# Unread matmuls in the waits, another order of the prologue and of the turns, and routed rows filled once per expert

## The diff under test

Matmuls whose result nobody reads (`keep_busy`, 128x128 by 128 columns, float32) are put ahead of six waits: 11 before the first scores; 8, 18, 1 and 7 before the four finishing steps of the last batch; 36 before the first tile. In the prologue the query projection goes before the first key projection, `q_stack` is cleared before the first inverse deviation, and the load of the last 16 batches of x and that of batch 2's context start later. In the loop the turns move from chunks 0, 7 and 11 to 4, 8 and 12, with the last of them alone waiting for the odd rows; some norms and queries of batch 1 move by one chunk. The fills per batch go: each expert's segment gets 256 rows more, and once, after the next to last batch's rank, 256 rows from the segment's end so far are filled. Only the last batch's sends wait for these fills.

```diff
-    TURN_AT = [0, 7, 11]
+    TURN_AT = [4, 8, 12]
+    THIRD_AT = 3
-    NORM_AT = [[5, 9, 15], [1, 4, 8, 11]]
-    QUERY_AT = [[6, 10, 17], [2, 5, 10, 13]]
+    NORM_AT = [[5, 9, 15], [2, 5, 9, 12]]
+    QUERY_AT = [[6, 10, 17], [3, 6, 11, 14]]
+    SPARE = 2 * P
+    SEG = CAP + SPARE
+    WAITS = {"first scores": 11, "project": 8, "tokens": 18, "gate": 1, "rank": 7, "first tile": 36}
...
 # sync
-            def fill_rows(b):
-
-                if later(b):
-                    sp.wait_ge(rows_filled, 16 * b)
-                sp.dma_start(expert_rows[0:E * CAP, :].rearrange("(e r) c -> r e c", e=E)[bass.ds(b * SQ, SQ)],
-                             fill[0:SQ, :].unsqueeze(1).broadcast_to([SQ, E, ROW])).then_inc(rows_filled, 16)
-
...
             for k in range(1, KSTEPS):
                 stack_third(0, 0, k)
+            sp.dma_start(x_all[:, X_PARTS[2], :], x[X_PARTS[2]].rearrange("b q d -> q b d")).then_inc(x_loaded[2], 16)
             spread_queries(1)
             sp.wait_ge(fill_step, 2)
-            fill_rows(0)
...
                     load_over(b + 2, p)
-                fill_rows(b + 1)
                 stack_keys(1 - p, b + 1)
...
+            sp.wait_ge(ends_ready, 1)
+            for e in range(E):
+                end = sp.value_load(row_ends[0:1, e:e + 1], min_val=0, max_val=E * SEG - SPARE)
+                sp.dma_start(expert_rows[bass.ds(end, SPARE), :].rearrange("(r n) c -> r n c", n=SPARE // P),
+                             fill[:].unsqueeze(1).broadcast_to([P, SPARE // P, ROW])).then_inc(rows_filled, 16)
...
 # gpsimd
-            invert_deviations(0)
             for p in range(2):
                 nc.gpsimd.memset(q_stack[p][:].bitcast(F32), 0.0).then_inc(q_stack_cleared, 1)
+            invert_deviations(0)
...
-                pool.wait_ge(rows_filled, 16 * (f + 1))
+                if isinstance(f, int) and f == B - 1:
+                    pool.wait_ge(rows_filled, 16 * E)
...
 # tensor
+            def keep_busy(into, times):
+
+                for _ in range(times):
+                    nc.tensor.matmul(into, w_turned[:, WO, :], w_turned[:, WV, :], start=True, stop=True)
+
...
             pe.wait_ge(w_turned_ready, 1)
+            pe.wait_ge(ctxT_ready, 2)
...
-            first_key(0)
             pe.wait_ge(xT_ready, 1)
             project_q(scores[:, 1, :]).then_inc(q_in_psum, 1)
+            first_key(0)
...
             pe.wait_ge(q_kept, 1)
+            keep_busy(scores[:, 3, 0:P], WAITS["first scores"])
             pe.wait_ge(q_stacked, QD)
...
+            pe.wait_ge(exp_ready, CHUNKS * B)
             for n, (name, k) in enumerate(FINISH):
+                keep_busy(scores[:, 0, 0:P], WAITS[name])
                 into_scratch(name, k, None, None, B - 1, scratch_use(B - 1, len(FINISH) + n),
...
+            keep_busy(scores[:, 0, 0:P], WAITS["first tile"])
             all_emptied(pe, B - 1, 2 * len(FINISH))
...
 # scalar
-            act.dma_start(x_all[:, X_PARTS[2], :], x[X_PARTS[2]].rearrange("b q d -> q b d")).then_inc(x_loaded[2], 16)
             def attend(b, p):
-                if not (isinstance(b, int) and b + 2 >= B):
+                if later(b) and not (isinstance(b, int) and b + 2 >= B):
...
                     nc.scalar.activation(probs_of(c), score_banks(c), ACT.Exp, scale=SCALE).then_inc(exp_ready, 1)
+                    if not later(b) and c == THIRD_AT:
+                        load_blocks(2, 0)
...
 # vector
                 if k == 0:
                     dve.wait_ge(ctx_loaded[1 - p], 16 * (i + 1 + p))
+                if k == KSTEPS - 1:
                     dve.wait_ge(ctx_over_loaded[1 - p], 16 * (OVER * (i + p) + 1))
...
+                if isinstance(f, int) and f == B - 2:
+                    dve.wait_ge(scratch_emptied[bank], use + 1)
+                    nc.vector.tensor_copy(row_ends[:], base[0:1, :]).then_inc(ends_ready, 1)
```

More of the change, by code:

```diff
@@ L99, in xattn_moe @@
     NT = (TOP * B * SQ + E * (P - 1)) // P
-    assert (NT - 1) % NB == 0 and CAP % P == 0
+    assert (NT - 1) % NB == 0 and SEG % P == 0 and SPARE >= SQ + P - 1
     assert sum(UNITS) == TILES * GROUPS and 2 * RING_UNITS == TILES * GROUPS
@@ L306, in xattn_moe @@
         unused = sb("unused", [1, E])
+        row_ends = sb("row_ends", [1, E], I32)
         table = sb("table", [1, 2, NT], I32)
@@ L318, in xattn_moe @@
                  q_and_ctx[0:SQ, 0:E * F].rearrange("q (b d) -> q b d", b=B)]
-        expert_rows = nc.dram_tensor("expert_rows", [E * CAP + P, ROW], F32, kind="Internal").ap()
+        expert_rows = nc.dram_tensor("expert_rows", [E * SEG + P, ROW], F32, kind="Internal").ap()
         outputs = nc.dram_tensor("expert_outputs", [TOP * B * SQ, D], F32, kind="Internal").ap()
@@ L401, in xattn_moe @@
         fill_step = sem("fill_step")
+        ends_ready = sem("ends_ready")
         rows_filled = sem("rows_filled")
@@ L545, in _ @@
                 stack_third(0, 0, k)
+            sp.dma_start(x_all[:, X_PARTS[2], :], x[X_PARTS[2]].rearrange("b q d -> q b d")).then_inc(x_loaded[2], 16)
             spread_queries(1)
             sp.wait_ge(fill_step, 2)
-            sp.dma_start(expert_rows[E * CAP:E * CAP + P, :], fill[:]).then_inc(spare_rows_filled, 16)
-            fill_rows(0)
+            sp.dma_start(expert_rows[E * SEG:E * SEG + P, :], fill[:]).then_inc(spare_rows_filled, 16)
             def during(b, p):
@@ L587, in load_tile @@
                     sp.wait_ge(y_ready, t - NB + 1)
-                row = sp.value_load(table[0:1, 1, bass.ds(t, 1)], min_val=0, max_val=E * CAP)
+                row = sp.value_load(table[0:1, 1, bass.ds(t, 1)], min_val=0, max_val=E * SEG)
                 sp.dma_start(tile_in[n], expert_rows[bass.ds(row, P), :]).then_inc(tile_loaded[n], 16)
@@ L656, in _ @@
             nc.gpsimd.iota(expert_ids_i[:], pattern=[[1, E]], base=0, channel_multiplier=0).then_inc(ids_step, 1)
-            nc.gpsimd.iota(base_i[:], pattern=[[CAP, E]], base=0, channel_multiplier=0).then_inc(ids_step, 1)
+            nc.gpsimd.iota(base_i[:], pattern=[[SEG, E]], base=0, channel_multiplier=0).then_inc(ids_step, 1)
             nc.gpsimd.iota(home_i[:], pattern=[[B * SQ, TOP]], base=0, channel_multiplier=1).then_inc(ids_step, 1)
@@ L699, in route @@
                     nc.gpsimd.indirect_dma_start(
-                        out=expert_rows[0:E * CAP, :], out_offset=bass.IndirectOffsetOnAxis(ap=row_atu[:, k:k + 1], axis=0),
+                        out=expert_rows[0:E * SEG, :], out_offset=bass.IndirectOffsetOnAxis(ap=row_atu[:, k:k + 1], axis=0),
                         in_=rows[:, k, :], in_offset=None).then_inc(rows_sent, 16)
@@ L1043, in _ @@
                     first_stack()
-            act.dma_start(x_all[:, X_PARTS[2], :], x[X_PARTS[2]].rearrange("b q d -> q b d")).then_inc(x_loaded[2], 16)
             def attend(b, p):
-                if not (isinstance(b, int) and b + 2 >= B):
+                if later(b) and not (isinstance(b, int) and b + 2 >= B):
                     if later(b, 2):
                         act.wait_ge(ctxT_ready, turns_before(b) + KSTEPS)
-                    elif b == 1:
+                    else:
                         act.wait_ge(scratch_filled, scratch_step(0, FIRST_STEPS[0].index(("turn", KSTEPS - 1))) + 1)
@@ L1368, in _ @@
             chain(nc.vector.tensor_copy(tiles_of[:], tiles_s[:]))
-            nc.vector.tensor_scalar(unused[:], tiles_of[:], -1.0, float(CAP // P), ALU.mult, ALU.add
+            nc.vector.tensor_scalar(unused[:], tiles_of[:], -1.0, float(SEG // P), ALU.mult, ALU.add
                                     ).then_inc(table_step, 1)
@@ L1387, in _ @@
             chain(nc.vector.tensor_tensor(tile_row, tile_no[:], tile_skipped, ALU.add))
-            nc.vector.tensor_scalar(table[:, 1, :], tile_row, float(P), float(E * CAP), ALU.mult, ALU.min
+            nc.vector.tensor_scalar(table[:, 1, :], tile_row, float(P), float(E * SEG), ALU.mult, ALU.min
                                     ).then_inc(table_ready, 1)
```

## The computation

```python
# x (32, 100, 128), ctx (32, 1444, 128); 16 heads of 8; 8 experts, top 2, F = 512; all float32
def xattn(Q, K, V, mask, W_q, W_k, W_v, W_o):
    q, k, v = heads(Q @ W_q.T), heads(K @ W_k.T), heads(V @ W_v.T)
    scores = clip(einsum('bhqd,bhkd->bhqk', q, k) / sqrt(8), -50, 50)
    p = exp(scores) * mask                       # mask over the query rows
    return merge(einsum('bhqk,bhkd->bhqd', p / sum(p), v)) @ W_o.T
def moe(x, gate_w, w1, w2):
    top_k_probs, top_k_idx = top_k(softmax(x @ gate_w), 2)
    comb = one_hot weights of the two experts, normalised to sum 1
    return sum over experts of comb * (gelu(x @ w1[e]) @ w2[e])
x = x + xattn(layernorm(x), ctx, ctx, mask, ...)
x = x + moe(layernorm(x), ...)
```

## The kernel as it stood

| | us |
| --- | --- |
| median of 3 timed runs (lowest, highest) | 1031.52 (1030.87, 1040.49) |
| time of the profiled execution | 1029.2 |
| its span | 1027.4 |
| TensorE matmul busy (share of the span) | 953.8 (93%) |
| VectorE, ScalarE, GpSimd busy | 808.5, 716.0, 340.0 |
| TensorE busy in 100 to 850 us, of 750 | 747.55 |
| TensorE matmul busy in 870 to 880 us (granted clock 0.58) | 1.71 |
| last rank matmul (L810) begins | 876.22 |
| first turn of a tile (L930) begins, after 8.74 idle | 885.45 |
| fills of `expert_rows` | 32 of 406.2 KB, of 172.70 MB moved in all |

### One profiled run, no edit

The page is one execution under the profiler, slowest core; times in us unless marked ns, Lnnn a source line. Parts: engine busy times, 40 slices in busy tenths (PEclk is TensorE's granted clock), DMA queues, the critical chain, the costliest instruction groups (busy, mean ns, idle before and its releaser), DMA issues.

```text
span 1027.4 us, 31365 instructions
## 1 busy us (share of the span) xinstructions
PE 953.8 (93%) x9974; PEld 695.5 (68%) x9975; DVE 808.5 (79%) x2140; ACT 716.0 (70%) x941; POOL 340.0 (33%) x422
## 2 busy tenths in 40 slices
PE   3799999999999999999999999999999996599980
PEld 2566666666666666666666666666666773599980
DVE  5477888888888888888888888888888985444433
ACT  2577878787878787878787878787878774244430
POOL 3182322222222222222222222222222234255554
PEclk9699999999999999999999999999999999699995
DMA  6755666666666666666666666666666663122216
GB/s 182 182 150 173 186 189 188 186 188 189 186 188 186 189 187 189 186 189 188 187 186 189 186 189 186 189 186 187 189 188 186 184 229 86 41 66 67 66 43 191
DMA packets 312438, 172.70 MB, mean 168 GB/s; under 512 B 205274, under 2 KB 260518, under 8 KB 312406
## 3 DMA queue, kind: packets, MB, share of 16 engines
q1 hardware_dynamic: 131898, 142.19, 42.4%
q10 hardware_dynamic: 175612, 23.48, 14.5%
q0 software_dynamic: 4896, 6.63, 2.1%
HBM read 36.83 MB, written 22.08 MB: 57 GB/s over the span
## 4 chain that ended last, share of the span: by engine, by line
PE 88%; DMA 2%; ACT 2%; issue 2%; SPq 2%; DVE 1%; POOL 1%; ACTq 1%; POOLq 0%; DVEq 0%
PE scores L816 32%; PE o_sum L828 28%; PE scratch L747 7%; PE scratch L756 7%; PE scores L940 5%; PE scores L951 5%; ACT probs L1058 2%; SPq L604 1%; DMA q_stack<-q_rep 1%; ACTq L979 1%; PE scratch L794 1%; DMA x_all<-in_x_dram 1%; PE scratch L751 0%; DMA q_and_ctx<-expert_outputs 0%; POOL rows L688 0%
## 5 line engine op out<-in xcount | busy, mean ns | idle before, releaser
L1058 ACT ACTIVATE probs<-scores 128x800 f32<-128x800 f32 (+1 forms) x640 | 603.8, 973 | 152.2 <-PE scores L816 139.8
L816 PE MATMUL scores<-q_stack,k_stack 128*128 128x400 f32 x1536 | 412.9, 385 | 15.2 <-DMA q_stack<-q_rep 9.2
L1214 DVE TENSOR_SCALAR probs<-probs 128x800 f32<-128x800 f32 (+1 forms) x640 | 402.4, 661 | 16.9 <-ACT probs L1058 11.8
L816 PEld LDWEIGHTS scores<-q_stack,k_stack 128*128 128x128 f32 x1536 | 250.8, 190 | 140.8 <-ACT probs L1058 84.1
L828 PE MATMUL o_sum<-probs,v_both 128*17 128x200 f32 x6144 | 304.0, 335 | 0.0
L828 PEld LDWEIGHTS o_sum<-probs,v_both 128*17 128x17 f32 x6144 | 158.4, 97 | 109.3 <-issue 39.9
L699 POOL DMA_INDIRECT expert_rows<-rows,row_atu x64 | 71.9, 1124 | 322.0 <-DVE row_atu L1301 290.2
L756 PE MATMUL scratch<-w_turned,ctxT 128*128 128x128 f32 x768 | 101.0, 275 | 0.0
L756 PEld LDWEIGHTS scratch<-w_turned,ctxT 128*128 128x128 f32 x768 | 99.7, 191 | 0.7 <-issue 0.3
L747 PE MATMUL scratch<-ctxT,w_turned 128*128 128x512 f32 x186 | 85.3, 567 | 0.0
L1154 DVE COPY v_both<-scratch 128x512 f32<-128x512 f32 x93 | 63.7, 685 | 20.4 <-PE scratch L756 20.4
(11 more groups left out here) (148 smaller groups left out, 665.7 us busy)
## 6 DMA issues: line engine op xcount, KB each, us to landing
k_stack<-k_hi SPq DMA_DIRECT2D x192, 256.0 KB, 3.5
k_stack<-k_lo SPq DMA_DIRECT2D x192, 256.0 KB, 4.8
expert_rows<-fill SPq DMA_DIRECT2D x32, 406.2 KB
q_and_ctx<-in_ctx_dram ACTq DMA_DIRECT2D x15, 720.0 KB
ctx_nat<-in_ctx_dram ACTq DMA_DIRECT2D x15, 720.0 KB
q_rep<-q_parts SPq DMA_DIRECT2D x126, 50.0 KB
q_stack<-q_rep SPq DMA_DIRECT2D x126, 50.0 KB, 2.6
v_both<-expert_rows SPq DMA_DIRECT2D x57, 65.0 KB, 1.8
```

Of the source, the lines that this page charges most:

```text
L816: last = nc.tensor.matmul(score_banks(c)[:, m, :], k_stack[p][:, g, t * P:(t + 1) * P], q_stack[p][:, :, g, :], start=True, stop=True)
L1058: nc.scalar.activation(probs_of(c), score_banks(c), ACT.Exp, scale=SCALE).then_inc(exp_ready, 1)
L1214: nc.vector.tensor_scalar(chunk, chunk, LOW, HIGH, ALU.max, ALU.min).then_inc(probs_ready, 1)
```

## Expected

From 100 to 850 us TensorE was taken as the limit, busy 448.32 of 450 us. Gains of 2.5 + 3.5 + 3, or 9 us, gave 1022.5 us, 8 times in 10 between 1018 and 1028.

## Timing with the edit

Faster: a run takes 1.2% less time than it did.

On the first chip the changed kernel takes 1023.64 us (median of 4; 1018.76 to 1026.26) where the kernel before takes 1031.78: a ratio of 0.988 (95% interval 0.984 to 0.992), 0.8% by the medians. On a second and a third chip it took 1019.23 and 1019.62 us where the kernel before took 1036.62 and 1035.41; the ratios there are 0.988 (0.983 to 0.993) and 0.9845 (0.981 to 0.988). The executions of one kernel scatter by more than the usual here, and that scatter turned out to be part of the answer. The profiled execution of the first result took 1026.26 us and is the slowest of its four.

What follows compares the result with a forecast made beforehand.

Steps and rivals of the forecast that it cites:

- The start of the first scores: Prologue: two loads out of the stacked queries' way and an earlier query projection bring the first scores 2.5 to 3 us sooner.
- The clock at the start: First pairs of chunks: 11 unread matmuls hold the clock, so scores take half the time; 3.5 us in all.
- The end: End of attention: at full clock, the first six groups of four matmuls and the short steps before give back about 3 us.
- six groups of four matmuls: End of attention: each group takes 0.89 us at full clock, not 1.71; with short steps before them, about 3 us.
- Queues that nobody waits for: Loop, 100 to 850 us: 13 MB less DMA relieves queues nobody waits for; the 32 fills are worth no time.
- The turns: Loop: turns in later chunks are worth no time, since the change takes no matmul out there.
- The strongest way to slower: At the end: low clock, unread matmuls outlast waits by 7 and 3 us, 1038 us; slower by over 1%: 0.05.
- The loop: From 100 to 850 us: TensorE is the limit, so neither the fills nor the later turns are worth time.

## Looking back

### Why the prediction was right in sum and off in its terms

It forecast 1022.5 us, and 1023.64 was measured. The main cause of the gain is that the first scores begin at about 21 us and not at 29.7. The rest is mostly the clock at the end. That the sum came out is partly luck: the start gave 6 us more than was forecast, and a cost in the loop that the prediction had put at nothing took 6 us in the first measurement. The changed kernel's two traced executions without that cost took 1019.00 us, a gain of 12.5 us on the kernel before and not of 9.

**The start of the first scores was mis-sized.** The prediction put 2.5 to 3 us on taking two loads (800 and 720 KB) out of the way of the stacked queries, together with the earlier query projection. It is 8.7 us. With the two loads alone put back the first scores start at 27.56 us and not 21.02, so the loads are 6.5 us of it. The DMA that stacks the last queries took 8.47 us in the kernel before, with them in its way, and 2.0 in the changed one. The prediction also did not see the clears on GpSimd: put back beside VectorE's normalisations they stretch these from 1.11 to 3.38 us, TensorE's projections begin 2.5 us later and run nearly twice as long, and the first scores move to 25.6 us. The parts overlap and do not add up.

**The clock at the start did not give 3.5 us.** The prediction had the 11 unread matmuls hold the clock through the first chunks. From the first scores to batch 1's load it takes 33.0 us in the kernel before, with the clock at half, and 30.5 us in a variant whose trace has it at 1.00 throughout, so a held clock is worth about 2.5 us. It was not held: in the three traces of the changed kernel it fell 4 to 7 us after the first scores (0.51, 0.54 and 0.81 in 25 to 30 us), where TensorE waits for exp between the chunks. The stretch took 33.3, 31.7 and 31.0 us, 0 to 2 us less than before. Without any unread matmul it is 33.5 us.

**The end was as forecast.** The prediction said 3 us from the clock there. The first tiles' four matmuls take 0.90 us and not 1.71. From the first tile to the end of the span it is 142.0 to 142.3 us in the three kernels without unread matmuls there, and 140.0 to 140.5 in all others. The finishing steps ahead of it give 0.3 to 0.8 us more. One reading in the sum was wrong without harm: it speaks of six groups of four matmuls at the low clock, and the trace of the kernel before has three, behind which the clock is full again (0.89 at 892.29 us). Taking all unread matmuls out costs 4.0 us by the medians, of which the traces put 2.9 at the end and 0.9 at the start.

**"Queues that nobody waits for" was the step that failed.** The prediction argued from a TensorE busy 99.6% of the loop that the loop's DMA costs nothing, and that 13 MB less of it is worth nothing. In the kernel before alone this is so: with only the new filling it took 1035.25 us beside 1035.41. But ScalarE issues the context loads itself, and an issue can be held, that is, occupy the engine for several us. In the first trace one took 4.70 us, where the usual is 0.55. TensorE stood 4.03 us for the exp behind it and ran on at half clock, and 6 us of the lead were gone. Those two executions without a held issue took 1019.00 us, and the changed kernel's lowest times on three chips are 1018.76, 1018.03 and 1017.63. With the fills per batch put back into the changed kernel its median rose from 1019.62 to 1032.10 us, with one issue of 8.41 us at the start of batch 1. So the fills matter together with the rest of the change, and with which part of it was not separated. With them per batch 30 or 31 of SyncE's issues of stacked keys take over 1.2 us, and at most 3 without. On SyncE nobody waits for that; on ScalarE the exp does. A reason that fits for batch 1 is that its load now comes at 52 to 54 us, close behind the deferred loads and the first fills; that was argued, not shown. Two variants without fills per batch had a held issue there too (5.60 and 3.46 us), so the fills are not its only cause.

**The turns** were forecast as worth nothing in the loop. With them put back the lowest execution is 1018.33 us, on another chip, and the changed kernel's is 1017.63 to 1018.76.

**The strongest way to slower**, unread matmuls at half clock that outlast their waits, did not come: the clock is 1.00 from 850 to 900 us in the first trace, and the 36 last end 0.4 us before the first tile has landed. In another trace it fell once, ahead of the first of these waits, and the attention's last matmuls took 4.58 us and not 2.90.

**The loop** was put at nothing. From VectorE's first to its last turn of the sums, one per batch, the kernel before takes 795.5 us and the changed kernel without a held issue 797.9 and 797.1. Part of this is in the last batch, 21.7 us before. It took 23.4 us in the trace where the clock fell, and 22.6 in the other, where TensorE waited 1.14 us for GpSimd's rows. The first batch adds 0.4 us (30.15 and not 29.79) in every variant with the new prologue.

Left open: what decides whether an issue is held, and why the kernel before scatters between 1031 and 1042 us. For the last, one trace has the first scores 2.0 us later in an execution 4.0 us longer, behind projections at the start that took nearly twice as long (the query's 1.54 us and not 0.83). The same happened in three variants of the changed kernel, so part of the scatter may be when TensorE becomes fast in the prologue.

### What to carry to other kernels

Before a large load is issued ahead of the first real work, look at what small DMA the critical path waits for at that time: 1.5 MB in its way cost 6.5 us of the start. An engine that both computes on the pace-setting path and issues DMAs can be stopped by the issue, so judge DMA traffic by the issuing engine's longest issue and not by TensorE's busy share; but two queues are also a resource, and moving the loads to the other queue cost 146 us. Unread matmuls pay where a wait stands right before a dense stretch; ahead of chunks that another engine paces, do not count on a few at the front: with the same 11 the clock in 25 to 30 us was 0.51, 0.54 and 0.81 in three executions, and 1.00 in three variants.

### What the runs showed of the hardware that was not expected

- A DMA issue of a context load on ScalarE takes 0.55 us nearly always, and 1.6 to 8.41 us now and then. The same issue of the same program took 0.55 us in one execution and 4.70 in another, and the exp behind it starts late by about that. The kernel before has one too, 3.55 us at 21.39, which costs nothing because the first exp is not due before 31.07. The Trainium skill (DMA: Bandwidth & Descriptors, section Issuing engines are not separate DMA queues) says that initiating DMAs on several engines only saves the sequencer's time, "which is usually small relative to the DMA itself". "Usually" holds here, but the time was 8.41 us once. The first half does not: with the loads issued by SyncE, ahead of the stacked keys, the kernel went from 1019 to 1165 us.
- GpSimd's clear of 128x1600 float32 values, twice, in 2.79 us, made four VectorE operations of 100x128 take 3.38 us in place of 1.11.
- TensorE's clock in 25 to 30 us differed between executions of the same program with nearly the same work before and in it: 0.54 with TensorE busy 3.74 of 5 us, 0.81 with 3.62 of 5, and in a variant that differs in no matmul 1.00 with 2.91 of 5. The issue of batch 1's load moved with it, from 54.3 to 51.5 us at the most.
- The speed of TensorE's first projections differed too, at the same place of the same prologue: two records of the query projection took 0.91 us in most executions and 1.49 to 1.70 in three others with the same prologue, where the first scores came 0.6 to 2.2 us later. In just these three the clock in 25 to 30 us was then 1.00. Why is open.
